# Latent attention in a two-layer kernel: another order of the score, transpose and value steps of a head

## The chip, the core and the metric

One core of a Trainium2 chip runs the whole program. The metric is device time in microseconds (us) of one launch, compared by medians. The engines work from queues of their own and meet at semaphores: PE (matmuls and transposes, writes PSUM), ACT (exponentials and copies), DVE (maxima, subtractions), POOL (SBUF work only), and SP, which issues DMAs.

## The reference

Two layers run over 1024 tokens of width 256, each a mixer and a feed-forward part with a residual: quadratic linear attention with 16 heads, a mixture of 16 experts plus a shared one, **latent attention with 16 heads**, and a gated feed-forward part. The change lies in the latent attention:

```python
q_latent = x @ wq_down
kv_latent = x @ wkv_down
...
scores = jnp.einsum('bthd,bshd->bhts', q, k) * scale
scores = jnp.where(causal[None, None], scores, jnp.finfo(scores.dtype).min)
probs = jax.nn.softmax(scores, axis=-1)
out = jnp.einsum('bhts,bshd->bthd', probs, v).reshape(b, t, H * D)
return out @ wo
```

## The kernel before

Float32 accuracy is reached with fp32r matmuls over numbers split into a high and a low part, so a product is three matmuls (high x high, low x high, high x low), and values take two.

One head of latent attention is made of these steps. A token tile is 128 tokens, and there are 8 of them. "Unit" i is the token tile 7 - i, with (8 - i) x 128 keys.

- **S0 to S7** (`a_scores`, L845 to L850, PE): the scores of a unit. Units 0 to 3 take two PSUM banks each, in turn banks 0, 1 and 2, 3; units 4 to 7 take banks 0 to 3, one each. So S(i) waits until the exponential of an earlier unit has read the bank: S0 for E5 of the head before, S1 for E7 of it, S2 for E0, S3 for E1, S4 and S5 for E2, S6 and S7 for E3.
- **M0 to M7** (`a_max`, L933, DVE): the negated row maximum. **E0 to E7** (`a_exp`, L927, ACT): the exponential with its row sum, each with a short read of the accumulator behind it.
- **T0 to T11** (`a_transpose`, L863, PE): probabilities are turned in groups of one key tile by up to four token tiles. T0 to T7 cover token tiles 4 to 7, T8 to T11 cover tiles 0 to 3. T0 waits for E3, T8 for E7. Groups share three PSUM banks, so T(n) waits for L(n - 3).
- **H0 to H11** (`a_group_hi`, L883, ACT) copies a group out as the high part, **L0 to L11** (`a_group_lo`, L888, DVE) makes the low part. Both go to one of four SBUF buffers, so H(n) waits for V(n - 4).
- **V0 to V11** (`a_values`, L874 and L876, PE): products with the latent values, summed in PSUM bank 7: V0 to V7 for the upper four token tiles, V8 to V11 for the lower four. After V7 and after V11 the bank is emptied by **O** (`a_out_low`, L940, ACT) and **A** (`a_out`, L946, DVE): O1 and A1 after V7, O0 and A0 after V11. V8 waits for A1 of its head, V0 for A0 of the head before.
- **W** (`a_weights_sum`, L954, DVE): the reciprocals of the row sums, which SP sends to DRAM and back, broadcast (L961, L966).
- POOL splits queries and keys of a later head (`head_split`, L907 to L913), once the scores of the head two earlier are done (two buffers), and once per pair of heads multiplies the output by the reciprocals and splits it (`a_normalise`, L976 to L980).

The order on each engine is written out by hand in `pe_head`, `act_head`, `dve_head` and in the POOL block. A prime marks a step of the head before (T8' is group 8 of head h - 1). Heads overlap: behind S0 of a head PE does T8', T9', V6', V7', and so on. Heads 0, 1, 2 and 15 are written straight, 3 to 14 run as a hardware loop of two heads. After head 15 `pe_last` finishes the groups, and PE goes on with the output projection (`o1_project`), of which 84 matmuls need only heads 0 to 13.

Of the kernel before, what the change touches and what calls it, by code (L numbers as in the profile page):

```python
# [23 lines left out]
NT = T // P  # L24
# [20 lines left out]
H1 = 16  # L45
# [14 lines left out]
def build(nc, x, consts, rot, wqk, wv0, wo0, wr, up, down, wd, wqn, wkn, wqr, wkr, wv, wo1, rope, gu, gsus, dnw, ds, out,  # L60
          stop_after=99, dbg=None):
    ctx = ExitStack()
    with ctx:
# [731 lines left out]
        HIGH = NT // 2  # L795
        GROUPS = 12
# [8 lines left out]
        def unit_tile(i):  # L805
            return NT - 1 - i
# [22 lines left out]
        def a_scores(pe, h, p, i):  # L829
            if i == 0:  # L830
                if isinstance(h, int) and h == 0:
                    pe.wait_ge(sem("a_hi"), 2)
                    pe.wait_ge(sem("a_lo"), 2)
                else:
                    pe.wait_ge(sem("h_hi"), 2 * h)
                    pe.wait_ge(sem("h_lo"), 2 * h)

            if prev := back(h, i, (3, 2, 2, 2, 2, 3, 3, 4)[i], NT):
                pe.wait_ge(sem("a_p"), 8 * prev[0] + prev[1] + 1)
            s, tt = s_view(i), unit_tile(i)  # L840
            keys = (tt + 1) * P
            for n0 in range(0, keys, 512):
                n1 = min(keys, n0 + 512)
                o = s[:, n0:n1]
                nc.tensor.matmul(o, QH[:, p, tile(tt)], KH[:, p, n0:n1], start=True, stop=False)  # L845
                nc.tensor.matmul(o, QH[:, p, tile(tt)], KL[:, p, n0:n1], start=False, stop=False)  # L846
                if n1 == keys:

                    nc.tensor.matmul(o[:, n1 - n0 - P:n1 - n0], IDR[:, :], MASKR[:, :], start=False, stop=False)
                last = nc.tensor.matmul(o, QL[:, p, tile(tt)], KH[:, p, n0:n1], start=False, stop=True)  # L850
            last.then_inc(sem("a_s"), 1)

        def a_transpose(pe, h, n):

            if n == 0:
                pe.wait_ge(sem("a_p"), 8 * h + HIGH)
            if n == NT:
                pe.wait_ge(sem("a_p"), 8 * h + NT)
            if prev := back(h, n, 3, GROUPS):
                pe.wait_ge(sem("a_l"), GROUPS * prev[0] + prev[1] + 1)  # L860
            sb, tiles = group_tiles(n)
            for tt in tiles:
                last = nc.tensor.transpose(PS[:, PT_BANKS + n % 3, tile(tt % HIGH)], p_rows(tt)[:, tile(sb)], IDF[:, :])  # L863
            last.then_inc(sem("a_t"), 1)

        def a_values(pe, h, n):

            if n == 0 and not (isinstance(h, int) and h == 0):
                pe.wait_ge(sem("a_n"), 2 * h)
            if n == NT:  # L870
                pe.wait_ge(sem("a_n"), 2 * h + 1)
            pe.wait_ge(sem("a_l"), GROUPS * h + n + 1)
            sb, cols = group_tiles(n)[0], group_cols(n)
            nc.tensor.matmul(PS[:, O_BANK, cols], KVHL[:, sb, :], PTH[:, n % 4, cols], start=(sb == 0), stop=False,  # L874
                             skip_group_check=True)
            nc.tensor.matmul(PS[:, O_BANK, cols], KVHL[:, sb, :], PTL[:, n % 4, cols], start=False,  # L876
                             stop=(n in (NT - 1, GROUPS - 1)), skip_group_check=True).then_inc(sem("a_o"), 1)

        def a_group_hi(act, h, n):
            act.wait_ge(sem("a_t"), GROUPS * h + n + 1)  # L880
            if prev := back(h, n, 4, GROUPS):
                act.wait_ge(sem("a_o"), GROUPS * prev[0] + prev[1] + 1)
            nc.scalar.copy(PTH[:, n % 4, group_cols(n)], pt_bank(n)).then_inc(sem("a_h"), 1)  # L883
# [51 lines left out]
        def a_out_low(act, h, block):  # L935

            act.wait_ge(sem("a_o"), GROUPS * h + (NT if block else GROUPS))
            if not (isinstance(h, int) and h == 0 and block):
                act.wait_ge(sem("a_n"), 2 * h + 1 - block)
            nc.scalar.copy(OLO[:], PS[KVR:P, O_BANK, :]).then_inc(sem("a_ol"), 1)  # L940
# [39 lines left out]
            nc.gpsimd.tensor_tensor(lo, o, f(hi), ALU.subtract).then_inc(sem("o_lo"), 1)  # L980

        def pe_head(pe, h, p, first=False):
            def turn(*groups):
                for n in groups:
                    a_transpose(pe, h - 1, n)

            def values(*groups):
                for n in groups:
                    a_values(pe, h - 1, n)
            a_scores(pe, h, p, 0)  # L990
            if not first:
                turn(8, 9)
                values(6, 7)
            a_scores(pe, h, p, 1)
            if not first:
                turn(10, 11)
            a_scores(pe, h, p, 2)
            if not first:
                values(8, 9)
            a_scores(pe, h, p, 3)  # L1000
            a_scores(pe, h, p, 4)
            if not first:
                values(10, 11)
            a_scores(pe, h, p, 5)
            a_transpose(pe, h, 0)
            a_transpose(pe, h, 1)
            a_scores(pe, h, p, 6)
            a_scores(pe, h, p, 7)
            a_transpose(pe, h, 2)
            a_transpose(pe, h, 3)  # L1010
            for n in (0, 2):
                a_values(pe, h, n)
                a_values(pe, h, n + 1)
                a_transpose(pe, h, n + 4)
                a_transpose(pe, h, n + 5)
            a_values(pe, h, 4)
            a_values(pe, h, 5)

        def pe_last(pe, h):
            for n in (8, 9):  # L1020
                a_transpose(pe, h, n)
            a_values(pe, h, 6)
            a_values(pe, h, 7)
            for n in (10, 11):
                a_transpose(pe, h, n)
            for n in range(8, GROUPS):
                a_values(pe, h, n)

        def act_head(act, h, p, first=False):
            for i in range(HIGH):  # L1030
                if not first:
                    a_group_hi(act, h - 1, NT + i)
                a_exp(act, h, p, i)
                if i == 0 and not first:
                    a_out_low(act, h - 1, 1)
            for i in range(HIGH):
                a_exp(act, h, p, HIGH + i)
                if i == 0 and not first:
                    a_out_low(act, h - 1, 0)
                a_group_hi(act, h, i)  # L1040
            for n in range(HIGH, NT):
                a_group_hi(act, h, n)

        def dve_head(dve, h, p, first=False):
            if not first:
                a_weights_sum(dve, h - 1, 1 - p)
            a_max(dve, h, p, 0)
            if not first:
                a_group_lo(dve, h - 1, 8)
                a_out(dve, h - 1, 1 - p, 1)  # L1050
            a_max(dve, h, p, 1)
            if not first:
                a_group_lo(dve, h - 1, 9)
            a_max(dve, h, p, 2)
            if not first:
                a_group_lo(dve, h - 1, 10)
                a_group_lo(dve, h - 1, 11)
            a_max(dve, h, p, 3)
            a_max(dve, h, p, 4)
            if not first:  # L1060
                a_out(dve, h - 1, 1 - p, 0)
            for i in range(5, NT):
                a_max(dve, h, p, i)
                a_group_lo(dve, h, i - 5)
            for n in range(3, NT):
                a_group_lo(dve, h, n)


        def o1_bank(tt):
# [192 lines left out]
        def _(pool):  # L1262
# [53 lines left out]
            pool.wait_ge(sem("k_hi"), 2)  # L1316
            pool.wait_ge(sem("k_lo"), 2)
            head_split(pool, 1, 1)
            with pool.Fori(0, H1 // 2 - 1) as i:
                head_split(pool, 2 * i + 2, 0)  # L1320
                head_split(pool, 2 * i + 3, 1)
                a_normalise(pool, i)
            nc.gpsimd.tensor_copy(W2H[:], W2[:]).then_inc(sem("w2_split"), 1)
            pool.wait_ge(sem("w2_split"), 1)
            nc.gpsimd.tensor_tensor(W2L[:], W2[:], f(W2H[:]), ALU.subtract).then_inc(sem("w2_split"), 1)
# [7 lines left out]
        def _(act):  # L1333
# [78 lines left out]
            def one(h, p, first=False, final=False):  # L1412
                act_head(act, h, p, first)
            loop_heads(act, one)
            a_group_hi(act, H1 - 1, NT)
            a_out_low(act, H1 - 1, 1)
            for n in range(NT + 1, GROUPS):
                a_group_hi(act, H1 - 1, n)
            a_out_low(act, H1 - 1, 0)
            ln_act(act, 3, LN3_BANKS)  # L1420
            act.wait_ge(sem("ld_dnw"), 16)
# [9 lines left out]
        def _(dve):  # L1431
# [114 lines left out]
            def one(h, p, first=False, final=False):  # L1546
                dve_head(dve, h, p, first)
            loop_heads(dve, one)
            a_weights_sum(dve, H1 - 1, 1)
            a_group_lo(dve, H1 - 1, 8)  # L1550
            a_out(dve, H1 - 1, 1, 1)
            for n in range(9, GROUPS):
                a_group_lo(dve, H1 - 1, n)
            a_out(dve, H1 - 1, 1, 0)

            def x3(tt):
# [19 lines left out]
        def _(pe):  # L1576
# [119 lines left out]
                    pe.wait_ge(sem("k_lo"), 2)  # L1696
                    pe.wait_ge(sem("k_hi"), 2)
            loop_heads(pe, one)
            pe_last(pe, H1 - 1)
            pe.wait_ge(sem("w2_split"), 2)  # L1700
            early = range(0, H1 // 2 - 1)
            for tt in range(4):
# [109 lines left out]
```

## Time and profile before

| | |
|---|---|
| median of 3 runs | 774.49 us (774.32 to 775.07) |
| profiled execution | 776.56 us, of which its span 774.8 us |
| heads 1 to 15, up to T8 of head 15 | 394.26 to 685.71 us |
| PE busy | 695.8 us, 90% |
| DVE, ACT, POOL busy | 502.5, 412.1, 344.0 us |

Times of rows are counted from the start of the span. Matmuls are pipelined: a row's start is the issue, and the next matmul starts before the row ends. So the distance between two starts tells how long PE took for one, and a distance larger than usual is a wait or a restart.

### The profile page before, as it was taken

To read this page: it belongs to the slowest core of one execution; us is meant where nothing else is said; L and a number is where in the kernel's file an instruction comes from. 1 tells how busy PE (TensorE), PEld (TensorE's weight loads), DVE (VectorE), ACT (ScalarE), POOL (GpSimd) and SP (SyncE) were. 2 spreads that over 40 slices of the span, in tenths; PEclk is the share of its full clock that TensorE was granted. 3 is DMA by queue.
4 is the path that set the end of the run, shared out by engine and by line. 5 is a ranking of instruction groups with operands and counts; after the bars stand their busy time and mean duration, and the time that the engine had idled before them with its cause. 6 is when DMAs were issued, how large, how long until landed. Compare 5 with 4: busy or idle time off the path is not lost.

```text
span 774.8 us, 14367 instructions
## 1 busy us (share of the span) xinstructions
PE 695.8 (90%) x4838; PEld 578.7 (75%) x4838; DVE 502.5 (65%) x918; ACT 412.1 (53%) x847; POOL 344.0 (44%) x334
## 2 busy tenths in 40 slices
PE   4979996999999988999699999999999999998998
PEld 3658885679999876787487777777777777788787
DVE  4476764598887825588566666666666666645563
ACT  4235553646565334256666666666666666640440
POOL 5256643433434304478533636363636363623310
PEclk9789999999999999999799999999999999999899
DMA  4014000950000000000000000000000000210001
GB/s 152 1 65 210 3 2 13 285 152 0 0 0 0 2 0 1 0 1 1 0 15 15 15 15 14 14 14 14 14 14 14 14 14 14 97 55 1 1 0 55
DMA packets 9674, 25.07 MB, mean 32 GB/s; under 512 B 3425, under 2 KB 7137, under 8 KB 8929
## 3 DMA queue, kind: packets, MB, share of 16 engines
q1 hardware_dynamic: 9632, 24.51, 10.0%
q8 instruction: 27, 0.44, 0.2%
q14 instruction: 15, 0.11, 0.1%
HBM read 23.40 MB, written 1.11 MB: 32 GB/s over the span
## 4 chain that ended last, share of the span: by engine, by line
PE 60%; DVE 17%; issue 10%; ACT 9%; POOL 1%; DMA 1%; ACTq 0%; DVEq 0%; SPq 0%; POOLq 0%
PE PS L153 11%; PE PS L154 10%; PE PS L155 10%; DVE RT L933 7%; PE PS L863 4%; PE PS L874 4%; PE PS L876 3%; PE PS L845 3%; ACT P L927 2%; PE PS L850 2%; PE PS L846 2%; ACT OLO L940 2%; PE PS L597 2%; PE PS L304 2%; DVE PTL L888 1%
## 5 line engine op out<-in xcount | busy, mean ns | idle before, releaser
L927 ACT ACTIVATE P<-PS,RT 128x1024 f32<-128x1024 f32 (+7 forms) x128 | 95.0, 743 | 59.3 <-DVE RT L933 59.1
L888 DVE TENSOR_TENSOR PTL<-PS,PTH 128x512 fp32r<-128x512 f32 x192 | 103.2, 553 | 27.8 <-ACT PTH L883 25.3
L883 ACT CAST PTH<-PS 128x512 fp32r<-128x512 f32 x192 | 88.3, 479 | 50.7 <-PE PS L863 48.5
L933 DVE TENSOR_REDUCE RT<-PS 128x1 f32<-128x1024 f32 (+7 forms) x128 | 95.2, 750 | 25.6 <-PE PS L850 25.1
L863 PE MATMUL PS<-IDF,P 128*128 128x128 f32 x576 | 83.4, 276 | 12.1 <-DVE PTL L888 12.1
L874 PE MATMUL PS<-PTH,KVHL 128*128 128x512 f32 x192 | 75.3, 399 | 15.2 <-DVE PTL L888 14.6
L863 PEld LDWEIGHTS PS<-IDF,P 128*128 128x128 f32 x576 | 65.8, 140 | 25.4 <-DVE PTL L888 16.1
L845 PE MATMUL PS<-KH,QH 128*128 128x512 f32 x192 | 74.1, 386 | 7.7 <-DVE KL L1541 6.1
L850 PE MATMUL PS<-KH,QL 128*128 128x512 f32 x192 | 72.4, 377 | 0.0
L976 POOL TENSOR_TENSOR QT<-QT,RLB 128x1024 f32 (+1 forms) x8 | 24.1, 3017 | 101.9 <-DVE QT L946 101.9
L846 PE MATMUL PS<-KL,QH 128*128 128x512 f32 x192 | 67.3, 350 | 0.0
L570 DVE SCALAR_TENSOR_TENSOR X<-PS,CMB,X 128x256 f32<-128x256 f32 x160 | 65.3, 475 | 0.0
L874 PEld LDWEIGHTS PS<-PTH,KVHL 128*128 128x128 f32 x192 | 36.2, 188 | 37.6 <-DVE PTL L888 33.9
L876 PE MATMUL PS<-PTL,KVHL 128*128 128x512 f32 x192 | 63.4, 348 | 0.0
L946 DVE TENSOR_TENSOR QT<-PS,OLO 64x512 f32 (+1 forms) x32 | 21.9, 683 | 47.9 <-ACT OLO L940 47.8
L845 PEld LDWEIGHTS PS<-KH,QH 128*128 128x128 f32 x192 | 36.8, 192 | 18.0 <-issue 7.7
L153 PE MATMUL PS<-DNH,AH 128*128 128x256 f32 x160 | 46.4, 290 | 2.5 <-DVE X L570 2.1
L154 PE MATMUL PS<-DNL,AH 128*128 128x256 f32 x160 | 45.2, 283 | 0.0
L155 PE MATMUL PS<-DNH,AL 128*128 128x256 f32 x160 | 45.2, 282 | 0.0
L549 ACT ACTIVATE RELU<-PS 128x512 f32<-128x512 f32 x40 | 23.6, 590 | 36.7 <-PE PS L155 36.7
L850 PEld LDWEIGHTS PS<-KH,QL 128*128 128x128 f32 x192 | 36.8, 192 | 4.3
L846 PEld LDWEIGHTS PS<-KL,QH 128*128 128x128 f32 x192 | 37.0, 193 | 3.1
(269 smaller groups left out, 1848.8 us busy)
## 6 DMA issues: line engine op xcount, KB each, us to landing
RLB<-sums SPq DMA_DIRECT2D x16, 256.0 KB, 3.3
WO<-in_wo SPq DMA_DIRECT2D x1, 3072.0 KB, 28.6
UP<-in_up SPq DMA_DIRECT2D x1, 2560.0 KB, 9.1
DOWN<-in_down SPq DMA_DIRECT2D x1, 2560.0 KB, 15.3
WQN<-in_wqn SPq DMA_DIRECT2D x1, 1536.0 KB, 6.1
WV<-in_wv SPq DMA_DIRECT2D x1, 1536.0 KB, 13.9
GU<-in_gu SPq DMA_DIRECT2D x1, 1536.0 KB, 8.6
X<-in_x SPq DMA_DIRECT2D x2, 512.0 KB, 3.9
```

The source lines that it names most:

```text
L153: nc.tensor.matmul(o, lh, rh, start=start, stop=False)
L154: nc.tensor.matmul(o, lh, rl, start=False, stop=False)
L155: return nc.tensor.matmul(o, ll, rh, start=False, stop=stop)
L845: nc.tensor.matmul(o, QH[:, p, tile(tt)], KH[:, p, n0:n1], start=True, stop=False)
L846: nc.tensor.matmul(o, QH[:, p, tile(tt)], KL[:, p, n0:n1], start=False, stop=False)
L850: last = nc.tensor.matmul(o, QL[:, p, tile(tt)], KH[:, p, n0:n1], start=False, stop=True)
L863: last = nc.tensor.transpose(PS[:, PT_BANKS + n % 3, tile(tt % HIGH)], p_rows(tt)[:, tile(sb)], IDF[:, :])
L874: nc.tensor.matmul(PS[:, O_BANK, cols], KVHL[:, sb, :], PTH[:, n % 4, cols], start=(sb == 0), stop=False, skip_group_check=True)
L883: nc.scalar.copy(PTH[:, n % 4, group_cols(n)], pt_bank(n)).then_inc(sem("a_h"), 1)
L888: nc.vector.tensor_tensor(PTL[:, n % 4, cols], pt_bank(n), f(PTH[:, n % 4, cols]), ALU.subtract)\
L927: nc.scalar.activation(p_rows(tt)[:, 0:(tt + 1) * P], s_view(i), ACT.Exp, bias=NM[:, c:c + 1], accum_out=LS[:, c:c + 1]).then_inc(sem("a_p ...
L933: nc.vector.tensor_reduce(NM[:, c:c + 1], s_view(i), axis=AX.X, op=ALU.max, negate=True).then_inc(sem("a_m"), 1)
```

## The change

Every engine does the same instructions on the same data. Their order within a head changes on PE, ACT and DVE:

- PE: `S0 V3' V4' T7' T8' S1 V5' V6' V7' S2 T9' T10' T11' S3 V8' V9' V10' S4 V11' S5 T0 T1 T2 S6 S7 T3 V0 V1 V2 T4 T5 T6`. Before: `S0 T8' T9' V6' V7' S1 T10' T11' S2 V8' V9' S3 S4 V10' V11' S5 T0 T1 S6 S7 T2 T3 V0 V1 T4 T5 V2 V3 T6 T7 V4 V5`.
- ACT: `E6' E7' H7' H8' E0 O1' E1 H9' H10' E2 H11' E3 O0' H0 H1 H2 E4 H3 E5 H4 H5 H6`. The last two exponentials of a head move into the next head's turn.
- DVE: `M0 L6' L7' L8' M1 W' A1' M2 L9' L10' M3 L11' M4 A0' L0 L1 L2 M5 L3 M6 L4 M7 L5`.
- POOL: the split of head 2i + 4 now stands ahead of the normalisation of pair i, in place of behind it.

The code after head 15 is adapted in the same way, so V3, V4, V5 and T7 of head 15, and E6, E7, H7, L6, L7 too, come after its last scores. The core of the diff (the lines of `h - 1` between the scores follow the list above):

```diff
         def pe_head(pe, h, p, first=False):
-            def turn(*groups):
-                for n in groups:
-                    a_transpose(pe, h - 1, n)
-
-            def values(*groups):
-                for n in groups:
-                    a_values(pe, h - 1, n)
             a_scores(pe, h, p, 0)
             if not first:
-                turn(8, 9)
-                values(6, 7)
+                a_values(pe, h - 1, 3)
+                a_values(pe, h - 1, 4)
+                a_transpose(pe, h - 1, 7)
+                a_transpose(pe, h - 1, 8)
...
+            a_transpose(pe, h, 2)
+            a_values(pe, h, 0)
+            a_values(pe, h, 1)
+            a_values(pe, h, 2)
+            a_transpose(pe, h, 4)
+            a_transpose(pe, h, 5)
+            a_transpose(pe, h, 6)
...
         def act_head(act, h, p, first=False):
+            if not first:
+                a_exp(act, h - 1, 1 - p, 6)
+                a_exp(act, h - 1, 1 - p, 7)
+                a_group_hi(act, h - 1, 7)
+                a_group_hi(act, h - 1, 8)
+            a_exp(act, h, p, 0)
+            if not first:
+                a_out_low(act, h - 1, 1)
+            a_exp(act, h, p, 1)
+            if not first:
+                a_group_hi(act, h - 1, 9)
+                a_group_hi(act, h - 1, 10)
+            a_exp(act, h, p, 2)
+            if not first:
+                a_group_hi(act, h - 1, 11)
+            a_exp(act, h, p, 3)
+            if not first:
+                a_out_low(act, h - 1, 0)
+            a_group_hi(act, h, 0)
+            a_group_hi(act, h, 1)
+            a_group_hi(act, h, 2)
+            a_exp(act, h, p, 4)
+            a_group_hi(act, h, 3)
+            a_exp(act, h, p, 5)
+            a_group_hi(act, h, 4)
+            a_group_hi(act, h, 5)
+            a_group_hi(act, h, 6)
 
...
         def dve_head(dve, h, p, first=False):
+            a_max(dve, h, p, 0)
+            if not first:
+                a_group_lo(dve, h - 1, 6)
+                a_group_lo(dve, h - 1, 7)
+                a_group_lo(dve, h - 1, 8)
+            a_max(dve, h, p, 1)
             if not first:
                 a_weights_sum(dve, h - 1, 1 - p)
...
             head_split(pool, 1, 1)
-            with pool.Fori(0, H1 // 2 - 1) as i:
-                head_split(pool, 2 * i + 2, 0)
+            head_split(pool, 2, 0)
+            with pool.Fori(0, H1 // 2 - 2) as i:
                 head_split(pool, 2 * i + 3, 1)
+                head_split(pool, 2 * i + 4, 0)
                 a_normalise(pool, i)
+            head_split(pool, H1 - 1, 1)
+            a_normalise(pool, H1 // 2 - 2)
             nc.gpsimd.tensor_copy(W2H[:], W2[:]).then_inc(sem("w2_split"), 1)
```

On PE, in the loop, the stretch around S3 (an `x6` or `x8` counts transposes in a row). Before, from the last matmul of S2 to the end of S3, with V8' and V9' between them:

```order
L850 MATMUL PS<-KH,QL 128x256
L874 MATMUL PS<-PTH,KVHL 128x512
L876 MATMUL PS<-PTL,KVHL 128x512
L874 MATMUL PS<-PTH,KVHL 128x384
L876 MATMUL PS<-PTL,KVHL 128x384
L845 MATMUL PS<-KH,QH 128x512
L846 MATMUL PS<-KL,QH 128x512
L850 MATMUL PS<-KH,QL 128x512
L845 MATMUL PS<-KH,QH 128x128
L846 MATMUL PS<-KL,QH 128x128
L849 MATMUL PS<-MASKR,IDR 128x128
L850 MATMUL PS<-KH,QL 128x128
```

After the change, from within S2 to the first matmul of V8':

```order
L846 MATMUL PS<-KL,QH 128x256
L849 MATMUL PS<-MASKR,IDR 128x128
L850 MATMUL PS<-KH,QL 128x256
L863 MATMUL PS<-IDF,P 128x128 x6
L845 MATMUL PS<-KH,QH 128x512
L846 MATMUL PS<-KL,QH 128x512
L850 MATMUL PS<-KH,QL 128x512
L845 MATMUL PS<-KH,QH 128x128
L846 MATMUL PS<-KL,QH 128x128
L849 MATMUL PS<-MASKR,IDR 128x128
L850 MATMUL PS<-KH,QL 128x128
L874 MATMUL PS<-PTH,KVHL 128x512
```

V8' and V9' have moved from ahead of S3 to behind it, and the transposes of T9', T10' and T11' have come between S2 and S3.

On PE, from the last scores of a head (S7) on. Before, up to V3:

```order
L849 MATMUL PS<-MASKR,IDR 128x128
L850 MATMUL PS<-KH,QL 128x128
L863 MATMUL PS<-IDF,P 128x128 x8
L874 MATMUL PS<-PTH,KVHL 128x512
L876 MATMUL PS<-PTL,KVHL 128x512
L874 MATMUL PS<-PTH,KVHL 128x512
L876 MATMUL PS<-PTL,KVHL 128x512
L863 MATMUL PS<-IDF,P 128x128 x7
L874 MATMUL PS<-PTH,KVHL 128x512
L876 MATMUL PS<-PTL,KVHL 128x512
L874 MATMUL PS<-PTH,KVHL 128x512
L876 MATMUL PS<-PTL,KVHL 128x512
```

After the change, up to T6, behind which S0 of the next head comes:

```order
L850 MATMUL PS<-KH,QL 128x128
L863 MATMUL PS<-IDF,P 128x128 x4
L874 MATMUL PS<-PTH,KVHL 128x512
L876 MATMUL PS<-PTL,KVHL 128x512
L874 MATMUL PS<-PTH,KVHL 128x512
L876 MATMUL PS<-PTL,KVHL 128x512
L874 MATMUL PS<-PTH,KVHL 128x512
L876 MATMUL PS<-PTL,KVHL 128x512
L863 MATMUL PS<-IDF,P 128x128 x9
```

T2 has moved ahead of S6, T3 has stayed behind S7, and the value products V0 to V2 come in one run, with T4 to T6 behind them in place of between them.

On ACT, from E6 of a head (before) and from E5 (after) to E0 of the next head. Before:

```order
L927 ACTIVATE P,RT<-PS,RT 128x256
L883 CAST PTH<-PS 128x512
L927 ACTIVATE P,RT<-PS,RT 128x128
L883 CAST PTH<-PS 128x512 x2
L883 CAST PTH<-PS 128x384
L883 CAST PTH<-PS 128x256
L883 CAST PTH<-PS 128x128
L883 CAST PTH<-PS 128x512
L927 ACTIVATE P,RT<-PS,RT 128x1024
```

After the change:

```order
L927 ACTIVATE P,RT<-PS,RT 128x384
L883 CAST PTH<-PS 128x512
L883 CAST PTH<-PS 128x384
L883 CAST PTH<-PS 128x256
L927 ACTIVATE P,RT<-PS,RT 128x256
L927 ACTIVATE P,RT<-PS,RT 128x128
L883 CAST PTH<-PS 128x128
L883 CAST PTH<-PS 128x512
L927 ACTIVATE P,RT<-PS,RT 128x1024
```

E6 and E7 (128x256, 128x128) now stand behind H6 of their head and ahead of H7 and H8.

## Rows read from the trace of the kernel before

**Rows 1.** Busy time of each engine in three stretches (windows):
```profile
core 0: us, PE busy (x) PEld busy (x) DVE busy (x) ACT busy (x) POOL busy (x), PEclk, DMA share, GB/s
394.26:685.71 291.45, 264.16 (x1561) 212.37 (x1561) 199.00 (x346) 188.98 (x450) 142.78 (x77) 1.00 0.07 22
471.54:491.02 19.48, 17.75 (x105) 14.31 (x106) 13.05 (x23) 12.61 (x30) 13.00 (x9) 1.00 0.04 14
716.90:723.70 6.80, 5.71 (x16) 4.64 (x17) 4.08 (x4) 1.96 (x2) 2.77 (x3) 0.50 0.00 0
```

**Rows 2.** PE in one head (timeline: start us, us, engine line, operands, idle before):
```profile
477.09 0.33 PE L850 MATMUL PS<-KH,QL 128*128 128x256 f32 x1
477.46 0.50 PE L874 MATMUL PS<-PTH,KVHL 128*128 128x512 f32 x1
477.80 0.40 PE L876 MATMUL PS<-PTL,KVHL 128*128 128x512 f32 x1
478.92 0.45 PE L874 MATMUL PS<-PTH,KVHL 128*128 128x384 f32 x1 [0.73 <-DVE PTL L888]
479.20 0.34 PE L876 MATMUL PS<-PTL,KVHL 128*128 128x384 f32 x1
479.59 0.51 PE L845 MATMUL PS<-KH,QH 128*128 128x512 f32 x1
...
484.74 0.62 PE L863 MATMUL PS<-IDF,P 128*128 128x128 f32 x4
486.09 0.66 PE L863 MATMUL PS<-IDF,P 128*128 128x128 f32 x4 [0.73 <-DVE PTL L888]
486.51 0.48 PE L874 MATMUL PS<-PTH,KVHL 128*128 128x512 f32 x1
486.82 0.40 PE L876 MATMUL PS<-PTL,KVHL 128*128 128x512 f32 x1
487.40 0.50 PE L874 MATMUL PS<-PTH,KVHL 128*128 128x512 f32 x1 [0.19 <-DVE PTL L888]
...
490.67 0.34 PE L874 MATMUL PS<-PTH,KVHL 128*128 128x384 f32 x1
490.84 0.34 PE L876 MATMUL PS<-PTL,KVHL 128*128 128x384 f32 x1
491.02 0.40 PE L845 MATMUL PS<-KH,QH 128*128 128x512 f32 x1
491.25 0.39 PE L846 MATMUL PS<-KL,QH 128*128 128x512 f32 x1
```

**Rows 3.** ACT and DVE in the head before that one (timeline):
```profile
456.06 0.58 ACT L940 COPY OLO<-PS 64x512 f32<-64x512 f32 x1
...
458.63 1.01 ACT L927 ACTIVATE P<-PS,RT 128x896 f32<-128x896 f32 x1 [1.48 <-DVE RT L933]
...
464.39 0.59 ACT L883 CAST PTH<-PS 128x512 fp32r<-128x512 f32 x1
...
465.70 0.68 DVE L888 TENSOR_TENSOR PTL<-PS,PTH 128x512 fp32r<-128x512 f32 x1
```

**Rows 4.** POOL: one normalisation and the split behind it (timeline):
```profile
465.63 3.00 POOL L976 TENSOR_TENSOR QT<-QT,RLB 128x1024 f32 x1 [12.13 <-DVE QT L946]
...
472.46 1.04 POOL L907 CAST QH<-QT 128x1024 fp32r x1
...
477.53 2.37 POOL L913 TENSOR_TENSOR KL<-KT,KH 64x1024 fp32r<-64x1024 f32 x1 [0.18 <-POOL KH L911]
```

**Rows 5.** The end of head 15 on PE (timeline):
```profile
685.71 0.93 PE L863 MATMUL PS<-IDF,P 128*128 128x128 f32 x7
...
689.89 0.33 PE L153 MATMUL PS<-W2H,QTR 128*128 128x256 f32 x1
```

**Rows 6.** The end of head 15 on POOL (timeline):
```profile
696.30 2.40 POOL L980 TENSOR_TENSOR QTR<-QT,QTR 128x1024 fp32r<-128x1024 f32 x1 [0.18 <-POOL QTR L978]
```

**Rows 7.** The page's DMA issues (KB each, us to landing):
```profile
RLB<-sums SPq DMA_DIRECT2D x16, 256.0 KB, 3.3
```

More of the change, by code:

```diff
@@ L982, in pe_head @@
         def pe_head(pe, h, p, first=False):
-            def turn(*groups):
-                for n in groups:
-                    a_transpose(pe, h - 1, n)
-            def values(*groups):
-                for n in groups:
-                    a_values(pe, h - 1, n)
             a_scores(pe, h, p, 0)
             if not first:
-                turn(8, 9)
-                values(6, 7)
+                a_values(pe, h - 1, 3)
+                a_values(pe, h - 1, 4)
+                a_transpose(pe, h - 1, 7)
+                a_transpose(pe, h - 1, 8)
             a_scores(pe, h, p, 1)
             if not first:
-                turn(10, 11)
+                a_values(pe, h - 1, 5)
+                a_values(pe, h - 1, 6)
+                a_values(pe, h - 1, 7)
             a_scores(pe, h, p, 2)
             if not first:
-                values(8, 9)
+                a_transpose(pe, h - 1, 9)
+                a_transpose(pe, h - 1, 10)
+                a_transpose(pe, h - 1, 11)
             a_scores(pe, h, p, 3)
+            if not first:
+                a_values(pe, h - 1, 8)
+                a_values(pe, h - 1, 9)
+                a_values(pe, h - 1, 10)
             a_scores(pe, h, p, 4)
             if not first:
-                values(10, 11)
+                a_values(pe, h - 1, 11)
             a_scores(pe, h, p, 5)
@@ L1006, in pe_head @@
             a_transpose(pe, h, 1)
+            a_transpose(pe, h, 2)
             a_scores(pe, h, p, 6)
             a_scores(pe, h, p, 7)
-            a_transpose(pe, h, 2)
             a_transpose(pe, h, 3)
[L1011 to L1027, printed above, removed]
@@ L1029, in act_head @@
-        def act_head(act, h, p, first=False):
[L1030 to L1042, printed above, removed]
@@ L1045, in dve_head @@
+        def dve_head(dve, h, p, first=False):
+            a_max(dve, h, p, 0)
+            if not first:
+                a_group_lo(dve, h - 1, 6)
+                a_group_lo(dve, h - 1, 7)
+                a_group_lo(dve, h - 1, 8)
+            a_max(dve, h, p, 1)
             if not first:
                 a_weights_sum(dve, h - 1, 1 - p)
-            a_max(dve, h, p, 0)
-            if not first:
-                a_group_lo(dve, h - 1, 8)
                 a_out(dve, h - 1, 1 - p, 1)
-            a_max(dve, h, p, 1)
+            a_max(dve, h, p, 2)
@@ L1052, in dve_head @@
             if not first:
                 a_group_lo(dve, h - 1, 9)
-            a_max(dve, h, p, 2)
+                a_group_lo(dve, h - 1, 10)
+            a_max(dve, h, p, 3)
             if not first:
-                a_group_lo(dve, h - 1, 10)
                 a_group_lo(dve, h - 1, 11)
-            a_max(dve, h, p, 3)
             a_max(dve, h, p, 4)
@@ L1061, in dve_head @@
                 a_out(dve, h - 1, 1 - p, 0)
[L1062 to L1066, printed above, removed]
+            a_group_lo(dve, h, 0)
+            a_group_lo(dve, h, 1)
+            a_group_lo(dve, h, 2)
+            a_max(dve, h, p, 5)
+            a_group_lo(dve, h, 3)
+            a_max(dve, h, p, 6)
+            a_group_lo(dve, h, 4)
+            a_max(dve, h, p, 7)
+            a_group_lo(dve, h, 5)
         def o1_bank(tt):
@@ L1414, in _ @@
             loop_heads(act, one)
-            a_group_hi(act, H1 - 1, NT)
+            a_exp(act, H1 - 1, 1, 6)
+            a_exp(act, H1 - 1, 1, 7)
+            a_group_hi(act, H1 - 1, 7)
+            a_group_hi(act, H1 - 1, 8)
             a_out_low(act, H1 - 1, 1)
-            for n in range(NT + 1, GROUPS):
-                a_group_hi(act, H1 - 1, n)
+            a_group_hi(act, H1 - 1, 9)
+            a_group_hi(act, H1 - 1, 10)
+            a_group_hi(act, H1 - 1, 11)
             a_out_low(act, H1 - 1, 0)
@@ L1548, in _ @@
             loop_heads(dve, one)
+            a_group_lo(dve, H1 - 1, 6)
+            a_group_lo(dve, H1 - 1, 7)
+            a_group_lo(dve, H1 - 1, 8)
             a_weights_sum(dve, H1 - 1, 1)
-            a_group_lo(dve, H1 - 1, 8)
             a_out(dve, H1 - 1, 1, 1)
-            for n in range(9, GROUPS):
-                a_group_lo(dve, H1 - 1, n)
+            a_group_lo(dve, H1 - 1, 9)
+            a_group_lo(dve, H1 - 1, 10)
+            a_group_lo(dve, H1 - 1, 11)
             a_out(dve, H1 - 1, 1, 0)
@@ L1698, in _ @@
             loop_heads(pe, one)
-            pe_last(pe, H1 - 1)
+            a_values(pe, H1 - 1, 3)
+            a_values(pe, H1 - 1, 4)
+            a_transpose(pe, H1 - 1, 7)
+            a_transpose(pe, H1 - 1, 8)
+            a_values(pe, H1 - 1, 5)
+            a_values(pe, H1 - 1, 6)
+            a_values(pe, H1 - 1, 7)
+            a_transpose(pe, H1 - 1, 9)
+            a_transpose(pe, H1 - 1, 10)
+            a_transpose(pe, H1 - 1, 11)
+            a_values(pe, H1 - 1, 8)
+            a_values(pe, H1 - 1, 9)
+            a_values(pe, H1 - 1, 10)
+            a_values(pe, H1 - 1, 11)
             pe.wait_ge(sem("w2_split"), 2)
```

## The prediction

> **What bounds the kernel now.** I read the stretches first, then PE's order in time inside one head, then who waits on ACT and POOL. Heads 1 to 15 take 291.45 us of the span of 774.8, so 19.43 us each; the head read closely takes 19.48 [rows 1]. PE is the busiest engine in it (17.75 us, against 13.05 for DVE, 12.61 for ACT, 13.00 for POOL in this head), at a granted clock of 1.00, the 2.4 GHz level. No other engine is near the head's length, so PE's own work or a chain through PE sets it.
>
> How much of the 19.48 us is work? Matmuls overlap, so I go by the distances between starts, not by the busy time. A matmul of 512 columns takes 0.23 (491.02 to 491.25), one of 384 takes 0.17 (490.67 to 490.84), four transposes 0.42 (486.09 to 486.51) [rows 2]. Against these five places in the head stand out [rows 2]:
> - 477.09 to 477.46 ahead of V8': 0.37 for a matmul that is smaller than 384 columns and so takes 0.17 at most, 0.20 over.
> - 477.80 to 478.92, V9' waits for L9': 1.12 in place of 0.23, 0.89 over.
> - 479.20 to 479.59 ahead of S3: 0.39 in place of 0.17, 0.22 over (it waits for E1).
> - 484.74 to 486.09, T3 waits for L0: 1.35 in place of 0.42, 0.93 over.
> - 486.82 to 487.40, V1 waits for L1: 0.58 in place of 0.23, 0.35 over.
>
> Together 2.59 us. Without waits PE needs 19.48 - 2.59 = 16.89 us per head; that is the floor, and the change can't go under it, since it takes no instruction away.
>
> The Trainium skill ("Perfetto Trace Analysis", Identifying the Most-Contended Engine) says the same about busy time, that matmul busy share is no measure of how near PE is to its limit, and wants the share of weight loads in its place. Here that is 14.31 of 19.48 us [rows 1]; as a floor it would allow 15 x (19.43 - 14.31) = 77 us of gain. The distances in rows 2 speak against it: a run of 512-column matmuls goes at 0.23 us each however free the weight load is.
>
> **The change part by part.** No instruction is added or removed, so the question is only which waits are left. I lay the new order out for one head, S0 starting at 0, PE at the distances above (scores: three matmuls per 512 keys plus a mask of 128: S0 1.5, S1 1.4, S2 1.25, S3 1.2, S4 0.9, S5 0.8, S6 0.55, S7 0.4; a value group of 512 columns 0.34 + 0.23 = 0.57 [rows 2]).
>
> PE's ends: S0 1.5, V3' V4' 2.6, T7' T8' 3.1, S1 4.5, V5' to V7' 5.4, S2 6.7, T9' to T11' 7.25, S3 8.5, V8' to V10' 9.9, S4 10.8, V11' 11.0, S5 11.8, T0 to T2 13.1, S6 S7 14.0, T3 14.5, V0 to V2 16.15, T4 to T6 16.9. A result is out about 0.16 later.
>
> Now what each waits for, with lengths of E1 1.01, O 0.58, H 0.59, L 0.68 [rows 3] and about 0.1 from one engine to the next:
> - *ACT's head start.* E6', E7' come behind H4' to H6' and end at 2.0. S1 needs E7' at 3.1, T8' at 2.7: covered, 0.7 to spare. H8' follows T8' and ends at 3.9, so E0 runs 3.9 to 5.2 (before it began at about 3.1). S2 needs E0 at 5.4: 0.2 to spare.
> - *Around S3.* V7' is out at 5.6, O1' runs 5.7 to 6.25, E1 (M1 done at 5.8) 6.3 to 7.35. S3 would start at 7.25 and starts at about 7.4: **a wait of 0.15**. This is the place where O1' queued in front of E1 on ACT decides; behind E1 stand H9', H10' and E2, and S4 needs E2 at 9.9, where it ends at 9.05.
> - *V8' to V10'.* A1' is done at 7.1, L8' at 4.6, L9' at 8.35, L10' at 8.7, against PE at 8.5, 9.1 and 9.55: the wait of 0.89 is gone, as is the 0.20 ahead of V8'.
> - *Around T3.* T0 is out at 12.5, H0 13.1, L0 13.9; T3 needs it at 14.0: 0.1 to spare, and the 0.93 is gone, since T2, S6 and S7 (1.4 us) now lie between T1 and T3. L1 14.5 and L2 15.1 are needed at 15.05 and 15.6: the 0.35 is gone too. A0' is done at 12.7, V0 needs it at 14.5.
> - *End of the head.* L3 at 16.1 for T6 at 16.7; E5 at 16.2 for S0 of the next head at 16.9.
>
> So of 2.59 us 0.15 stays. Every second head also goes round the hardware loop; T6 is a short step to hide that behind, and I allow 0.1 to 0.2 there, on average 0.1. Bounds for a head: 16.9 (nothing waits) and 18.2 (half of the 2.59 comes back). I take 17.0, near the floor, because all but two of the margins are 0.5 us or more. **Heads 1 to 15: 15 x 17.0 = 255.0 against 291.45, -36.4 us.**
>
> *POOL.* A normalisation with its splits takes 465.63 to 472.46 = 6.8 us, a split 472.46 to 479.9 = 7.4 [rows 4]; a pair of heads needs 21.7 of 34 us. In the new order the split of head 2i + 4 starts when the scores of 2i + 2 are done (14.0 in that head) and is done 4.5 into the next; it is needed 12 us later. The normalisation then runs to 11.4, and the odd split starts at 14.0 as its data allow. No cost. The copies through DRAM take 3.3 us for the second leg [rows 7] and are needed by this normalisation alone.
>
> *Head 0.* V3, V4, V5 and T7 leave it: 0.57 + 0.57 + 0.4 = -1.55 us; I take -1.6. The rest of it keeps its work.
>
> *The tail.* These steps come back behind head 15, where no scores hide anything. Before, 685.71 to 689.89 = 4.18 us [rows 5]. In the new order: V3 to 0.6, V4 waits for L4 (to 1.8), T8 waits for E7 (2.05, to 2.5), V5 to V7 3.4, T9, T10 3.85, T11 waits for L8 (4.05), V8 waits for O1 and A1, behind W on DVE (5.0), V9 to V11 to 6.6. **+2.4 us.** Bounds: +1.6 (only the work) and +4. Then come 84 matmuls (10.1 us), which cover the last normalisation: before it ended at 698.70 [rows 6], 13.0 us after 685.71. Now W stands at 4.0 in place of 0.2; 1.6 to the second DMA, 3.3 to its landing and 7.0 of normalisation give 16.0, against 16.7 for PE. Covered by 0.7; if it isn't, all that is late goes on the end.
>
> **Sum:** -36.4 - 1.6 + 2.4 = -35.6 us. The profiled execution (776.56 us, span 774.8) becomes 740.9; from the median, 774.49 - 35.6 = **738.9 us**. What lies outside the attention doesn't change.
>
> **The rivals.**
> 1. *Half of the waits come back* (20 in 100). The two chains with margins of 0.1 to 0.2, V7' - O1' - E1 - S3 and T0 - H0 - L0 - T3, are longer than laid out, and each restart of PE costs 0.1 to 0.2. For it: in this trace every wait is followed by such a restart (0.22 ahead of S3). Against: S2 and S4 have room. A head of 18.0: 15 x 1.43 = -21.4, -1.6, +2.4: 753.9; a head of 17.5 gives 746.4.
> 2. *Clock* (4 in 100). After the last attention the granted clock is 0.50, 1.2 GHz, for 6.8 us [rows 1], behind the layer norm. If the gaps of the new tail bring one such stretch, 6.8 us of dense work at half speed cost 3.4 us: 742.3.
> 3. *PE isn't the floor by distances* (2 in 100): the reading by weight loads. With ACT's 12.61 us and its links above it, a head of 14.5 would give -74 + 0.8: 701. A page's rule stands behind this (the Trainium skill, as above); rows 2 speak against it.
> 4. *Slower than before* (3 in 100). ACT takes its queue in order. E0 now stands behind H7' and H8', which stand behind T8', which stands behind E7' of the head before; E1 stands behind O1'. If this ring (S0, M0, E0, S2 and back) sets the head, each link's delay adds up: it decides from E1 ending at 9.8 in place of 7.35, for then S3 is 2.43 us late and the head is back at 19.43. At 10.2 the head is 19.8: 15 x 0.4 + 0.8 = +6.8, 781.3. Against: that needs 2.4 us of delay on a chain of four steps.
> 5. *No change* (1 in 100): POOL's new order makes a split late and PE waits for it. It has 12 us to spare.
>
> **How the numbers follow.** The forecast, 738.9, has 70 in 100, with a range of its own of 735 to 744 (head of 16.9 and tail of 1.6 below, head of 17.3 above). Rival 1 lies between 744 and 756. For 8 in 10 I take 734 to 751, which leaves out the upper third of rival 1, rivals 3 and 4. No change that a measurement can tell is 0.2%, 1.5 us. Faster: 70 + 20 + 4 + 2 = 96; same 1; slower 3.
>
> **What would show it.** In the changed profile heads should be 17.0 us apart, with PE busy near or over its time and the granted clock 1.00; the waits of V9 and T3 for L (0.73 each) gone; a small wait of S3 for E1, on ACT E1 directly behind O1; POOL idle ahead of each split. The tail from T6 of head 15 to the first projection matmul should be 6.6 us, and PE should not wait for the last normalisation. Wrong would be: S3 starting later than 7.8 after S0, T3 waiting for L0 by more than 0.3, or PE waiting for a split on POOL.

## The result: 0.934 of the time before, and the profile after

The changed kernel takes 723.79 us (median of 4 runs, 723.55 to 727.84) against 774.78 us before on the same chip: a ratio of 0.9342, 95% interval 0.9323 to 0.9362, so 51 us less. The forecast was 738.9 us, 35.6 us less, and its range (734 to 751) did not hold the time. The sign and the place were right; the gain was 15 us larger.

| us | before | after | difference | forecast |
|---|---|---|---|---|
| first matmul of head 0, from the span's start | 376.31 | 374.62 | -1.7 | 0 |
| head 0 | 17.94 | 16.05 | -1.9 | -1.6 |
| heads 1 to 15 | 291.45 | 241.28 | **-50.2** | -36.4 |
| tail, to the first projection matmul | 4.18 | 6.18 | +2.0 | +2.4 |
| from there to the end of the span | 84.9 | 83.9 | -1.0 | 0 |
| span | 774.8 | 722.0 | -52.8 | -35.6 |

Nearly all of the miss, 13.7 of 17.2 us of span, lies in one term, the length of a head: 17.0 forecast, 16.09 measured. Heads 1 to 15 and one head of the changed kernel (windows; they answer to [rows 1]):

```profile
core 0: us, PE busy (x) PEld busy (x) DVE busy (x) ACT busy (x) POOL busy (x), PEclk, DMA share, GB/s
390.67:631.95 241.28, 241.22 (x1564) 216.71 (x1562) 195.49 (x345) 185.81 (x451) 145.50 (x78) 1.00 0.08 25
454.91:471.00 16.09, 16.08 (x108) 14.45 (x105) 12.97 (x23) 12.38 (x31) 13.29 (x8) 1.00 0.06 17
```

PE now counts as busy for all of the head, at an unchanged granted clock of 1.00. The head is shorter than the 16.89 us that I had called PE's floor. So that floor was wrong, and PE's order in time inside a head shows where (the changed kernel's timeline, PE: start us, us, engine line, operands):

```profile
461.29 0.82 PE L863 MATMUL PS<-IDF,P 128*128 128x128 f32 x6
462.12 0.50 PE L845 MATMUL PS<-KH,QH 128*128 128x512 f32 x1
462.46 0.40 PE L846 MATMUL PS<-KL,QH 128*128 128x512 f32 x1
...
468.63 0.48 PE L874 MATMUL PS<-PTH,KVHL 128*128 128x512 f32 x1
468.94 0.40 PE L876 MATMUL PS<-PTL,KVHL 128*128 128x512 f32 x1
469.18 0.39 PE L874 MATMUL PS<-PTH,KVHL 128*128 128x512 f32 x1
469.41 0.39 PE L876 MATMUL PS<-PTL,KVHL 128*128 128x512 f32 x1
```

The value product V1 (469.18) takes 0.39 us and the next matmul starts 0.23 behind it. In the kernel before, the same product (487.40 in [rows 2]) takes 0.50, and the next one starts 0.34 behind:

```profile
487.74 0.40 PE L876 MATMUL PS<-PTL,KVHL 128*128 128x512 f32 x1
```

The layout had the same 0.34 at V8' (477.46 to 477.80 in [rows 2]) as a part of the cost of a value group. It is the mark of an input that came just in time. In the changed kernel only S3 (462.12, 0.50 us, next start 0.34 behind) still has it, once per head, where the forecast had put its one remaining wait. One look-alike has to be told apart: a first matmul behind transposes (V0, 468.63) takes 0.48 and the next starts 0.31 behind although its input was there 0.6 us before; the transpose ahead of it is shorter by as much (`bench` below).

The tail (PE, then POOL; to be held against [rows 5] and [rows 6]):

```profile
631.95 0.48 PE L874 MATMUL PS<-PTH,KVHL 128*128 128x512 f32 x1
...
636.67 0.50 PE L874 MATMUL PS<-PTH,KVHL 128*128 128x512 f32 x1 [0.50 <-DVE QT L946]
...
638.13 0.33 PE L153 MATMUL PS<-W2H,QTR 128*128 128x256 f32 x1
```
```profile
640.78 3.25 POOL L976 TENSOR_TENSOR QT<-QT,RLB 128x1024 f32<-128x1024 f32 x1 [15.12 <-DMA RLB<-sums]
```

PE waits there for A1 ahead of V8, as laid out. The last normalisation now waits for the DMA of the reciprocals, no longer for A0, and stays covered by the 84 matmuls.

### The profile page after: what moved, and what is told of

Read it like the earlier page. It is cut to its first block, busy times and chain, and to the rows that moved or that the text cites. A ratio compares the mean times of both kernels' runs of the same rounds, so it can differ in the third digit from the quotient of the medians.

```text
span 722.0 us, 14347 instructions
## 1 busy us (share of the span) xinstructions
PE 669.3 (93%) x4838; PEld 580.7 (80%) x4838; DVE 498.6 (69%) x918; ACT 409.0 (57%) x847; POOL 344.2 (48%) x334
## 4 chain that ended last, share of the span: by engine, by line
PE 81%; DVE 9%; ACT 4%; issue 3%; POOL 1%; DMA 1%; SPq 0%; DVEq 0%; ACTq 0%; POOLq 0%
PE PS L153 11%; PE PS L154 10%; PE PS L155 10%; PE PS L863 9%; PE PS L850 6%; PE PS L845 6%; PE PS L846 5%; PE PS L876 5%; PE PS L874 5%; PE PS L597 2%; PE PS L304 2%; PE PS L771 2%; PE PS L849 1%; PE PS L209 1%; PE PS L317 1%
## 5 line engine op out<-in xcount | busy, mean ns | idle before, releaser
L888 DVE TENSOR_TENSOR PTL<-PS,PTH 128x512 fp32r<-128x512 f32 x192 | 100.3, 551 | 24.1 <-ACT PTH L883 24.0
L883 ACT CAST PTH<-PS 128x512 fp32r<-128x512 f32 x192 | 83.9, 484 | 32.8 <-PE PS L863 32.7
L863 PE MATMUL PS<-IDF,P 128*128 128x128 f32 x576 | 76.7, 273 | 0.1
L874 PE MATMUL PS<-PTH,KVHL 128*128 128x512 f32 x192 | 66.4, 350 | 0.9 <-DVE QT L946 0.5
L907 POOL CAST QH<-QT 128x1024 fp32r (+1 forms) x15 | 15.6, 1040 | 78.3 <-PE PS L850 72.5
L560 DVE TENSOR_TENSOR AL<-RELU,AH 128x512 fp32r<-128x512 f32 x40 | 27.4, 691 | 17.6 <-ACT RELU L555 17.6
```

Of the source, the lines that this page charges most:

```text
L888: nc.vector.tensor_tensor(PTL[:, n % 4, cols], pt_bank(n), f(PTH[:, n % 4, cols]), ALU.subtract)\
```

## The experiments

Runs of one kernel spread by up to 5.5 us either way, while a head keeps its length from trace to trace (last section). So the verdicts rest on the length of a head in the trace. It is taken from S0 of head 1 to S0 of head 15, divided by 14; there the changed kernel has 16.09 (16.10 when run again) and the one before 19.46. Single heads of the changed kernel lie within 0.1 us of its mean.

| kernel | head, us | median, us | ratio to before (95%) |
|---|---|---|---|
| after | 16.09 | 723.8 | 0.934 (0.932 to 0.936) |
| v8_first | 15.81 | 720.6 | 0.930 (0.926 to 0.935) |
| mixed | 16.10 | 725.6 | 0.935 (0.932 to 0.939) |
| m1_before | 18.81 | 763.6 | 0.985 (0.978 to 0.991) |
| no_trail | 17.47 | 747.1 | 0.963 (0.960 to 0.966) |
| pool_old | 16.11 | 725.6 | 0.936 (0.932 to 0.939) |
| v8v9_first | 17.01 | 743.0, one run | |
| exp_home | 16.10 | 726.5, one run | |

**Theory A:** an input that comes just in time costs PE more than the idle time shown: the first matmul behind the wait takes 0.11 us longer too. **Rival B:** the shorter distances come from what stands beside what (values in runs of three, fewer changes between transposes and matmuls).

**v8_first.** Edit, in `pe_head`:
```diff
                 a_transpose(pe, h - 1, 11)
+                a_values(pe, h - 1, 8)
             a_scores(pe, h, p, 3)
             if not first:
-                a_values(pe, h - 1, 8)
                 a_values(pe, h - 1, 9)
```
Expected: 

> After, with V8' moved ahead of S3 (V9' and V10' stay behind it). Theory A (a PE step whose input arrives just in time costs PE a gap and also 0.11 us more on its first matmul; with margin neither): S3 no longer waits for E1, so its 0.17 us gap and 0.11 us long first distance go: head 16.10 -> 15.8 to 15.9 us, total -3 to -5 us against after (about 719.5). Rival B (the shorter distances of after come from what stands beside what, not from margins): S3 behind a value product costs what it costs behind transposes, head 16.0 to 16.1, total within 1.5 us of after.

Measured: a head of 15.81 us, 0.28 less. The timeline around S3 in this kernel:

```profile
461.65 0.40 PE L876 MATMUL PS<-PTL,KVHL 128*128 128x512 f32 x1
461.88 0.39 PE L845 MATMUL PS<-KH,QH 128*128 128x512 f32 x1
462.11 0.40 PE L846 MATMUL PS<-KL,QH 128*128 128x512 f32 x1
```

S3 (461.88) now takes 0.39 and the next start is 0.23 behind, in place of 0.50 and 0.34 in the changed kernel: the 0.11 went together with the 0.17 of gap, as theory A had it. With PE busy 15.81 of 15.81 us and no step left with the mark, this is PE's floor for this order of the steps, 1.08 us under the one I forecast with. Whether another order goes lower is not shown; `mixed` gives no hint of it.

**mixed.** Edit, in `pe_head`:
```diff
             a_values(pe, h, 0)
-            a_values(pe, h, 1)
-            a_values(pe, h, 2)
             a_transpose(pe, h, 4)
+            a_values(pe, h, 1)
             a_transpose(pe, h, 5)
+            a_values(pe, h, 2)
             a_transpose(pe, h, 6)
```
Expected: 

> After, with T3 V0 T4 V1 T5 V2 T6 in place of T3 V0 V1 V2 T4 T5 T6: two more changes from transposes to value products per head, all inputs there 0.1 us or more ahead. Theory A (only margins count): head 16.1 +- 0.05, total as after. Rival B (a change of kind costs 0.08 us each, since the first value matmul behind transposes has 0.32 in place of 0.23): head 16.26, total +2.4 us.

Measured: 16.10 us. Two more changes of kind per head cost nothing, which speaks against rival B.

**bench** measures the disputed cost by itself (one run, used for its trace alone). Behind the last step of the changed kernel stand, with k = 0, 1, 2, 3, 4, 5, 6, 8, four rounds each (and then transposes and matmuls in turn). `BENCH_FILL[n]` is k; in each round ACT waits for `b_t`, copies bank 0 out in 0.59 us and signals `b_a`:
```python
                if n:
                    pe.wait_ge(sem("b_a"), n)
                nc.tensor.matmul(PS[:, 0, :], wt[n % 8], mv, start=True, stop=True)
                nc.tensor.matmul(PS[:, 0, :], wt[(n + 1) % 8], mv, start=True, stop=True).then_inc(sem("b_t"), 1)
                for j in range(BENCH_FILL[n]):
                    nc.tensor.matmul(PS[:, 1 + j % 2, :], wt[(n + j) % 8], mv, start=True, stop=True)
```
Expected: 

> After, with more work behind it that changes nothing: PE does two matmuls of 512 columns, ACT copies the bank out (0.6 us), PE meanwhile does k = 0 to 8 more matmuls of 512 columns and only then needs ACT's signal; then transposes and matmuls in turn, and each kind alone. Theory A: with k of 4 or more (margin over 0.1 us) every distance is 0.23 us; with the signal just in time or late (k up to 3) the first distance behind the wait is 0.34 us, though no idle time longer than a few hundredths shows at the margin's edge. Rival B: the first distance is 0.34 behind every wait, whatever the margin. Behind transposes: the first matmul's distance is 0.31, and the last transpose's only 0.03, so that a change of kind costs nothing in sum (under 0.03 us).

Measured (the timeline around one wait for k = 2, k = 3 and k = 5, PE and its weight loads, PEld):

```profile
747.06 0.19 PEld L1771 LDWEIGHTS PS<-DNWL,DNWH 128*128 128x128 f32 x1 [0.65 <-ACT EX L1450]
747.07 0.50 PE L1771 MATMUL PS<-DNWL,DNWH 128*128 128x512 f32 x1 [0.21 <-ACT EX L1450]
...
749.88 0.19 PEld L1771 LDWEIGHTS PS<-DNWL,DNWH 128*128 128x128 f32 x1 [0.42 <-ACT EX L1450]
749.88 0.50 PE L1771 MATMUL PS<-DNWL,DNWH 128*128 128x512 f32 x1
750.22 0.39 PE L1772 MATMUL PS<-DNWL,DNWH 128*128 128x512 f32 x1
...
764.41 0.19 PEld L1771 LDWEIGHTS PS<-DNWL,DNWH 128*128 128x128 f32 x1
764.64 0.39 PE L1771 MATMUL PS<-DNWL,DNWH 128*128 128x512 f32 x1
```

With time to spare (k = 5) the weight load starts 0.23 ahead of its matmul, during the one before, and the matmul takes 0.39. With a signal just in time it starts with the matmul (749.88 both), which then takes 0.50 and holds the next one back by 0.11. Neither the weights nor the moving data come from ACT here: the wait stands ahead of the pair in the program, and the weight load waits too. Work alone would make a round 0.91 us long for k = 2 and 1.14 for k = 3 ((k + 2) x 0.227). The rounds at the full clock with k = 2 and k = 3 both take 1.41. So PE lost 0.50 and 0.27, and the row shows 0.21 idle for k = 2 and none for k = 3: **0.27 to 0.29 us of a late input is not seen as idle time.** (k = 0 agrees: 0.95 lost, 0.68 shown.) With k = 4 the rounds take 1.40 to 1.42 against 1.36 of work and the first distance is 0.25 or 0.26, a loss of 0.05; with k = 5 or more each distance is 0.227. The copy on ACT ends 0.05 us ahead of the waiting matmul for k up to 3, 0.13 to 0.14 ahead for k = 4 and 0.35 ahead for k = 5. My expectation was off at one place: it had k = 4 as free of waits. Alternation of four transposes and two matmuls takes 0.90 a round against 0.89 for the same pieces in runs (4 x 0.109 + 2 x 0.227): the first matmul behind transposes has 0.31, but the last transpose only 0.03. (The rounds with k = 1 and the first two with k = 2, in which the granted clock was 0.50, 1.2 GHz, for all or a part, are left out.)

**m1_before**, one swap on DVE in the kernel before:
```diff
-                a_out(dve, h - 1, 1 - p, 1)
             a_max(dve, h, p, 1)
             if not first:
+                a_out(dve, h - 1, 1 - p, 1)
                 a_group_lo(dve, h - 1, 9)
```
Expected: 

> Before, with one swap on DVE alone: M1 ahead of A1' in place of behind it. In before M1 waits 1.4 us behind A1' (which waits for O1', behind E0) though S1 is done. Theory A: E1 comes 1.0 us or more earlier, S3 and V9' lose their waits, head 19.45 -> 18.4 to 18.7, total -11 to -15 us, near 761. Rival (the head is set by the later chain T0-H0-L0-T3 and by A0 behind O0): the time is waited for at T3 instead, total within 4 us of before.

Measured: 18.81 us a head, 0.65 less, against 0.75 to 1.05 expected. The 0.89 ahead of V9' is gone, and a smaller wait has come ahead of V8', as its row shows:

```profile
455.79 0.50 PE L874 MATMUL PS<-PTH,KVHL 128*128 128x512 f32 x1 [0.41 <-DVE QT L946]
```

A1' is now the later one on DVE, and V8' stands ahead of S3 and waits for it. One swap gives a fifth of the gain (0.65 of 3.37 us). T3, V1 and V3 still wait for L as before, and S4 waits for E2 by 0.2 more (mean over heads 3 to 13); they need other moves.

**no_trail.** Edit, in `pe_head` (and the same behind the loop):
```diff
-                a_values(pe, h - 1, 3)
-                a_values(pe, h - 1, 4)
-                a_transpose(pe, h - 1, 7)
                 a_transpose(pe, h - 1, 8)
...
-                a_values(pe, h - 1, 5)
                 a_values(pe, h - 1, 6)
...
             a_transpose(pe, h, 6)
+            a_values(pe, h, 3)
+            a_values(pe, h, 4)
+            a_transpose(pe, h, 7)
+            a_values(pe, h, 5)
```
Expected: 

> After, but V3, V4, T7, V5 stand at the end of their own head, as before the change (V6, V7 behind S0 and S1 of the next). Inputs L4, L5 arrive late: V4 then waits about 0.4 us and V5 0.6 us. Theory A: head 16.1 -> 17.2 to 17.6, total +15 to +22 us against after. Rival (ACT's and DVE's new orders alone gave the gain, the trailing is not needed): total within 3 us of after.

Measured: 17.47 us a head, 1.38 more. V4, 466.22 us into the span, waits for L4:

```profile
466.22 0.50 PE L874 MATMUL PS<-PTH,KVHL 128*128 128x512 f32 x1 [0.39 <-DVE PTL L888]
```

By the distance from 465.43, less 0.23, that wait is 0.56. V5 and V6 come just in time too, and S2 now waits for E0 (0.40 by the distances, mean over heads 3 to 13). So the trailing of the values is worth 1.38 of the 3.37 us a head; all the other moves, on PE (V8' and V9' behind S3, T2 ahead of S6), ACT and DVE, still give 1.99 without it. I did not separate them.

**v8v9_first**: V9' ahead of S3 too.
```diff
                 a_transpose(pe, h - 1, 11)
-            a_scores(pe, h, p, 3)
-            if not first:
                 a_values(pe, h - 1, 8)
                 a_values(pe, h - 1, 9)
+            a_scores(pe, h, p, 3)
+            if not first:
                 a_values(pe, h - 1, 10)
```
Expected: 

> After, with V8' and V9' both ahead of S3 (in v8_first V8' alone). In v8_first V9' starts 0.33 us after its input L9', behind S3; ahead of S3 it is reached 1.1 us earlier. Theory A: PE waits for L9' there, about 0.5 to 0.8 us counted from V8' + 0.46, and its first distance is 0.28 in place of 0.17 to 0.22; head 15.81 -> 16.3 to 16.6 us. Rival (S3 ready at once behind them wins the time back): head 15.8 to 15.9.

Measured: 17.01 us, more than the upper end of 16.6. V9' waits for L9' (0.59 idle in the row below; by the distance from 470.29, the start of the matmul before it, less its 0.23, 0.76), and since everything behind it is late, V11' becomes a step just in time as well.

```profile
471.28 0.44 PE L874 MATMUL PS<-PTH,KVHL 128*128 128x384 f32 x1 [0.59 <-DVE PTL L888]
```

One value product too early gives back four times what the right one had won. Of the 1.2 us, by the lengths of the steps against `v8_first` (means over heads 3 to 13), 0.87 lie at V8' and V9' and 0.34 at S4, V10' and V11'.

**pool_old** (POOL's old order in the changed kernel). Expected: 

> After, with POOL's old order (splits of heads 2i + 2 and 2i + 3, then the normalisation of pair i). A split of 7.4 us and a normalisation of 6.8 us per pair stand against two heads of 16.1: the split of head 2i + 4 then starts behind a normalisation that waits for A0 and the reciprocals, at about 12.7 + 6.8 = 19.5 after S0 of head 2i + 2, and ends at about 27, needed at 32.2. Theory: no cost, total as after within 1 us. Rival (POOL's order was needed at the shorter head): PE waits for the split in every second head, +1 us or more per pair, +7 us or more.

```diff
-            head_split(pool, 2, 0)
-            with pool.Fori(0, H1 // 2 - 2) as i:
+            with pool.Fori(0, H1 // 2 - 1) as i:
+                head_split(pool, 2 * i + 2, 0)
                 head_split(pool, 2 * i + 3, 1)
-                head_split(pool, 2 * i + 4, 0)
                 a_normalise(pool, i)
-            head_split(pool, H1 - 1, 1)
-            a_normalise(pool, H1 // 2 - 2)
```
Measured: 16.11 us. The change on POOL is worth nothing here.

**exp_home** (E6 and E7 in their own head). Expected: 

> After, with E6 and E7 back in their own head on ACT (H4 E6 H5 E7 H6 in place of H4 H5 H6 and E6' E7' at the next head's start); ACT's first step behind S0 is then H7'. By the layout of after E7' ends at 1.75 after S0 in place of 1.79 and H6' at 2.1 in place of 0.98, both before they are needed (T8' at 2.6, L6' behind M0 at 2.9). Theory: head 16.05 to 16.15, as after. Rival (the deferral of the two exponentials is a part of the gain): head over 16.3.

```diff
             if not first:
-                a_exp(act, h - 1, 1 - p, 6)
-                a_exp(act, h - 1, 1 - p, 7)
                 a_group_hi(act, h - 1, 7)
...
             a_group_hi(act, h, 4)
+            a_exp(act, h, p, 6)
             a_group_hi(act, h, 5)
+            a_exp(act, h, p, 7)
             a_group_hi(act, h, 6)
...
-            a_exp(act, H1 - 1, 1, 6)
-            a_exp(act, H1 - 1, 1, 7)
```
Measured: 16.10 us. The two deferred exponentials are worth nothing either: both places lie between their inputs and their use.

**after_again and v8_again**, five rounds each beside one another. Expected: 

> The changed kernel once more, beside the next one on the same chip: head 16.09 us, ratio 0.934 +- 0.003.

 And: 

> v8_first once more, beside the changed kernel. Theory A: head 15.81 us and 15.3 x 0.28 = 4.3 us less than the changed kernel in the medians of the same chip (3 to 5.5).

Measured: 727.4 us (721.4 to 729.2), ratio 0.937 (0.933 to 0.940), and 721.3 us (716.9 to 724.2), ratio 0.929 (0.925 to 0.932). The medians lie 6.1 us apart, more than the 3 to 5.5 expected. The intervals don't overlap. At equal mean clock the pairs of runs differ by 4: 728.07 and 724.19 at 0.962, 725.12 and 721.17 at about 0.969. That is near the 4.2 that the heads give (15 x 0.28). So `v8_first` beats both kernels.

## Why the prediction was wrong, point by point

- *What bounds the kernel:* right. PE bounds it, and the waits of V9' and T3 for L are gone.
- *The step that failed* is the floor, "Without waits PE needs 19.48 - 2.59 = 16.89 us per head; that is the floor, and the change can't go under it". The 2.59 was too small by 1.08, for two reasons. First, I measured each gap only up to the start of the matmul that waited. The 0.11 behind it, in the first distance (487.40 to 487.74), I took for work, and even wrote it into the layout as "0.34 + 0.23 = 0.57"; ready groups take 0.46. At V8', V9', S3 and V1 together this is 0.44. Second, I looked only at places that stood out. Averaged over heads 3 to 13 of the kernel before, nine steps started within 0.1 us of their input: S2, S3, S4, T0, T3, V1, V3, V8, V9. Of these S2, S4, T0 and V3 were not in my list; their delays were small, and the busy time hid them. Against the same steps in `v8_first` they make about 0.55 (an estimate from the means of the distances). Together 1.0 of the 1.08 us. `v8_first` shows the floor: 15.81.
- *The working on top of the floor:* 16.89 + 0.15 for S3 + 0.1 for the loop is 17.14; the 17.0 was rounded down towards the floor. The layout, too, reaches 16.9 only because T4 to T6, nine transposes, have 0.75 in it; at 0.42 for four they take 0.95. Kept to its own terms the forecast would have been 741.0, 2.1 us further off.
- *The wait of S3 for E1:* right in place and chain (O1' ahead of E1 on ACT). Forecast 0.15, measured 0.28 with its share in the first distance.
- *Head layout:* by the layout, S3 was to start at 7.4 and T3 at 14.0; measured 7.2 and 13.35 (means over heads 3 to 13). The order of events held. The value groups (0.57, measured 0.46) and S4 and S5 (0.9 and 0.8, measured 0.81 and 0.69) were too long by the same error, S0 a little too short (1.5, measured 1.59).
- *The loop:* 0.1 us a head was allowed for going round it; heads alternate by no more than 0.05. It costs nothing that can be told here.
- *POOL:* right, and `pool_old` shows that the edit itself is neutral.
- *Head 0 and the tail:* -1.6 and +2.4 forecast, -1.9 and +2.0 measured. Head 0 is no sharp figure: when the changed kernel ran again it took 15.7 us at a granted clock of 0.89, against 16.05 at 0.81. The normalisation stays covered: it starts at 640.78, ends at about 647.8, and the 84 matmuls run until 648.2.
- *Rivals:* none of the five came. Rival 3, with 2 in 100, was right only in that PE's floor lies below the distances I had called work; its mechanism, weight-load time, and its head of 14.5 us were not what happened, and in time the forecast was nearer (15 us off, rival 3 23). Of rival 2, no stretch of half clock was added: behind the tail the changed kernel has 3.4 us at 0.50 (from 667.5), the one before 6.8 [rows 1]. The Trainium skill ("Perfetto Trace Analysis", Identifying the Most-Contended Engine) calls matmul busy share a poor measure of headroom and names MFU (the matmuls' arithmetic as a share of the peak) and the weight loads' busy share in its place. The trace agrees in so far as matmul busy was 100% in the changed kernel while 0.28 us a head was still to be had. The loads' share is 0.90 there and 0.91 at the floor, so it isn't 1 at the limit either.
- *The signs of being wrong* that I had named did not come: S3 started at 7.2, not later than 7.8, T3 did not wait 0.3 for L0, and PE waited for no split. They all looked for a head longer than forecast; none for a shorter one.
- *The range* had the floor as its lower end. With a head of 16.9 and a tail of 1.6 the terms give 736.6, not the 735 written there, and the 734 lies just below. A bound that rests on one head's distances and on a guess of what is work deserved some width below.

## What to carry to other kernels

Before you call a distance between two matmuls "work", compare it with the same shape at a place where all inputs are long there; a first matmul of 0.50 in place of 0.39 us, with no transpose ahead of it, is a wait, whatever the idle column says. Put enough finished work between a producer and its use that the input is there a weight load ahead: in `bench` an input 0.35 us ahead of its matmul cost nothing, one 0.13 ahead 0.05 us, and one at the shortest distance seen, 0.05, 0.27 us or more. And one step moved too far (V9' ahead of S3) costs more than the right move gains.

## What the runs showed of the hardware

- A late input costs PE up to 0.27 to 0.29 us that no idle time shows, for matmuls of 512 columns with weights of their own (`bench`).
- Four fp32 transposes take 0.436 us, and a matmul of 512 fp32r columns 0.227 (`bench`); going from transposes to matmuls and back costs 0.01.
- The time outside the attention differs between executions with the granted clock. Five traced executions whose heads all take 16.09 to 16.11 us (the changed kernel twice, `mixed`, `pool_old`, `exp_home`) have spans from 720.3 us (mean clock 0.976) to 724.7 (0.967), and none has a stretch at 0.50 in heads 1 to 15. The runs without a trace go the same way: the changed kernel took 721.4 us at a mean of 0.978 and 729.2 at 0.960. That also bears on the -1.7 and -1.0 us of the first table, which lie outside the change.
